# Attention 2: moving a weight group's transfers behind three swaps, and the slots at which its quarters are split

## The diff under test

The four transfers of weight group 1 are issued after the swaps of stages 0, 1 and 2 instead of before them. For every group the four quarters are split at slots 4, 6, 8 and 10 of the 16 slots of a group, instead of 1, 4, 7 and 10 (ScalarE's part in that slot, VectorE's at the end of the next one). The amounts moved and computed stay the same.

```diff
-    SPLIT_AT = {1: 0, 4: 1, 7: 2, 10: 3}
+    SPLIT_AT = {4: 0, 6: 1, 8: 2, 10: 3}
...
                 for dst, src in group_weights(m, dram, g):
                     sp.dma_start(dst, src).then_inc(self.w_loaded, 16)
 
-            load_weights(1)
             for P in range(self.STAGES):
                 slot = P - 3
+                if slot == 0:
+                    load_weights(1)
                 if slot > 0 and slot % (PAIRS * NB) == 13 and slot // (PAIRS * NB) < KV - 2:
                     load_weights(slot // (PAIRS * NB) + 2)
                 self.sp_swap(sp, P)
```

## The computation

```python
x = x + layernorm(attention_1(layernorm(x)))              # 4 x 256 tokens, 256 wide, 16 heads of 16
h = rmsnorm(layernorm(x), ln1_w)
q = rope((h @ Wq).reshape(B, S, 32, 128))                  # attention 2: 32 heads of 128
k = rope((h @ Wk).reshape(B, S, 4, 128)); v = (h @ Wv).reshape(B, S, 4, 128)
attn = softmax(causal(q @ k.T / sqrt(128)))                # each k, v head serves 8 query heads
x2 = layernorm(x) + (attn @ v).reshape(B, S, 4096) @ Wo
# then a router over 32 experts and a shared expert, top 8, layernorm, and the sum with x
```

## The kernel as it stood

| what | value |
| --- | --- |
| median of 3 runs (lowest, highest) | 948.74 us (947.99, 953.07) |
| the profiled execution: its own time, its span | 950.87 us, 948.8 us |
| PE (TensorE matmul) busy | 867.5 us, 91% |
| DVE (VectorE) busy | 616.5 us, 65% |
| ACT (ScalarE) busy | 570.5 us, 60% |
| POOL (GpSimd) busy | 455.9 us, 48% |
| DMA queue q1 | 61.41 MB, 22.2% of 16 engines |
| mean granted clock of TensorE | 0.97 of full speed |

### One profiled run, no edit

The page is one execution under the profiler, slowest core; times in us unless marked ns, Lnnn a source line. Parts: engine busy times, 40 slices in busy tenths (PEclk is TensorE's granted clock), DMA queues, the critical chain, the costliest instruction groups (busy, mean ns, idle before and its releaser), DMA issues. The chain is left out here.

```text
span 948.8 us, 18792 instructions
## 1 busy us (share of the span) xinstructions
PE 867.5 (91%) x6108; PEld 802.1 (85%) x6108; DVE 616.5 (65%) x1620; ACT 570.5 (60%) x1570; POOL 455.9 (48%) x486
## 2 busy tenths in 40 slices
PE   5799998767999999999999999978999999999994
PEld 4699897657999998999899999867888888888884
DVE  5456667647787787778777777755444544544546
ACT  6788888656766766667666667654333333433333
POOL 3743334357867766777776777720222222221221
PEclk9799999978999999999999999997999999999998
DMA  7001000131114111421111111200433333333321
GB/s 234 1 1 46 22 23 1 59 93 39 35 46 142 38 45 35 114 66 46 34 46 35 46 45 36 51 1 18 144 116 116 114 98 115 101 114 116 112 82 45
DMA packets 50246, 63.34 MB, mean 67 GB/s; under 512 B 5728, under 2 KB 36064, under 8 KB 50176
## 3 DMA queue, kind: packets, MB, share of 16 engines
q1 hardware_dynamic: 49088, 61.41, 22.2%
q10 hardware_dynamic: 1088, 1.05, 0.3%
HBM read 41.86 MB, written 1.18 MB: 45 GB/s over the span
## 5 line engine op out<-in xcount | busy, mean ns | idle before, releaser
L639 POOL TENSOR_TENSOR b_prob<-b_prob,b_rsum 128x256 f32<-128x256 f32 (+1 forms) x128 | 104.7, 839 | 108.3 <-DVE b_rsum L621 108.3
L73 PE MATMUL banks<-act_t,b_w 128*128 128x256 f32 (+1 forms) x392 | 129.3, 330 | 3.9 <-DVE b_work L1194 2.8
L74 PE MATMUL banks<-act_t,b_w 128*128 128x256 f32 (+1 forms) x392 | 127.2, 324 | 0.0
L75 PE MATMUL banks<-act_t,b_w 128*128 128x256 f32 (+1 forms) x392 | 127.0, 324 | 0.0
L1955 ACT ACTIVATE moe_hid<-banks 128x512 fp32r<-128x512 f32 x66 | 39.5, 598 | 124.1 <-DVE banks L2046 124.1
L1355 ACT ACTIVATE b_prob<-banks,b_negmax 128x128 f32<-128x128 f32 (+1 forms) x256 | 103.6, 416 | 13.3 <-DVE b_negmax L1342 12.9
L2039 DVE TENSOR_TENSOR moe_gated<-banks,moe_share 128x512 f32<-128x512 f32 x66 | 45.6, 691 | 85.0 <-PE banks L75 80.9
L1211 ACT ACTIVATE b_qt<-b_work 128x512 fp32r<-128x512 f32 x64 | 40.5, 632 | 97.5 <-POOL b_work L1206 97.5
L639 POOL TENSOR_TENSOR a_prob<-a_prob,a_rsum 128x256 f32<-128x256 f32 x64 | 52.0, 834 | 82.2 <-DVE a_rsum L621 82.2
L1206 POOL TENSOR_TENSOR b_work<-b_work 128x512 f32<-128x512 f32 x64 | 86.7, 1355 | 9.2
L1202 POOL TENSOR_TENSOR b_work<-b_work,rope_t 128x512 f32<-128x512 f32 x64 | 84.2, 1315 | 8.2 <-DMA b_work<-b_work 8.2
(11 more groups left out here) (237 smaller groups left out, 3026.0 us busy)
## 6 DMA issues: line engine op xcount, KB each, us to landing
b_work<-b_work SPq DMA_DIRECT2D x128, 128.0 KB, 2.3
moe_share<-gates SPq DMA_DIRECT2D x32, 512.0 KB, 3.6
b_w_raw<-in_b_wq SPq DMA_DIRECT2D x4, 1024.0 KB, 5.5
b_w_raw<-in_b_wo SPq DMA_DIRECT2D x4, 1024.0 KB, 9.6
a_src_t<-act_t SPq DMA_DIRECT2D x5, 512.0 KB, 2.9
moe_w_raw<-in_wg SPq DMA_DIRECT2D x16, 128.0 KB, 2.2
moe_w_raw<-in_wu SPq DMA_DIRECT2D x16, 128.0 KB, 2.3
moe_w_raw<-in_wd SPq DMA_DIRECT2D x16, 128.0 KB, 2.3
```

Of the source, the lines that this page charges most:

```text
L73: nc.tensor.matmul(out, w_lo, m_hi, start=start, stop=False, skip_group_check=skip)
L74: nc.tensor.matmul(out, w_hi, m_lo, start=False, stop=False, skip_group_check=skip)
L75: return nc.tensor.matmul(out, w_hi, m_hi, start=False, stop=stop, skip_group_check=skip)
L639: last = self.m.nc.gpsimd.tensor_tensor(rows, rows, rsum[:, :, t:t + 1].to_broadcast([PART, 2, width]), ALU.mult)
```

## On the chip

The edit hardly moved the run time (-0.41%).

| what | before | after |
| --- | --- | --- |
| median of 20 runs (lowest, highest) | 948.26 us (945.86, 953.22) | 944.33 us (941.16, 948.63) |
| the profiled execution: its own time, its span | 950.87 us, 948.8 us | 944.55 us, 942.5 us |

The ratio is 0.9959, with a 95% interval of 0.9948 to 0.9970: the changed kernel is 3.9 us faster (2.8 to 4.9 us by the interval), or 0.41%. The forecast was 5.6 us.

The account below looks back on a forecast made before the run. At the entry of attention 2 TensorE was taken to wait for the first rotated queries, held by a swap queued behind weights; then GpSimd's chain. Gain 5.0 + 1.0 - 0.4 = 5.6 us, to 943.1 us, range 940.6 to 945.7 us.

Parts of the forecast that it names:

- The swap comes first and GpSimd starts 5.2 us earlier: Entry of attention 2: the first swap no longer queues behind 2.3 MB of weights; GpSimd starts at about 190.7 us, not 195.95.
- The swap of stage 3 is caught behind the weights and limits this to 5.0 us: Weights occupy the queue from about 195 to 206 us; swap 3 lands near 207 us, so the gain there is 5.0 us.
- The first split leaves the opening and the rotation beside it gets faster, 1.0 us: Before the k transpose at 223.63 us: VectorE's 1.92 us part leaves, GpSimd's rotation returns from 2.38 to 1.33 us.
- Denser splits give back 0.4 us: Four splits in seven slots instead of ten may cost 0.4 us of the gain.
- The case that the forecast held likeliest, faster by over 0.5%: Whole kernel: faster by over 0.5%, chance 0.69; within 0.5% had 0.28, slower by over 0.5% 0.03.

## Review

### Why the forecast had the right direction and too large a size

The main cause of the 3.9 us is that the exchange of the first query tile between partition halves (the swap) is issued ahead of 2.3 MB of weights and no longer lands only when they do: GpSimd's first rotation starts 8.14 instead of 10.61 us after the start of attention 2, and 6.65 instead of 11.55 us in another pair of executions. A smaller cause is that VectorE's part of the first split no longer runs beside GpSimd's rotation of stage 4, which is 1.1 us of the way to the k transpose of the second batch. With the splits moved alone the kernel took 948.07 us against 948.58 us of before, with the transfers moved as well 944.82 us in the same set of runs: the move of the transfers is worth 3.3 us there. That full DMA engines hold the swap beside the weights, and not only its place in the queue, is shown weakly: issued from ScalarE's own queue while the weights were in flight, it still landed about when they did, and the first rotation started after 10.70 us.

With the transfers moved alone it took 947.10 us, so the two halves alone add up to 2.0 us where both together gave 3.8 us. The intervals of these runs (0.002 of the time either way for each half) do not resolve the 1.8 us between. In the one trace of the transfers moved alone the k transpose came 2.8 us later, counted from the start of attention 2, than in the changed kernel at low clock. Of this 1.1 us was the rotation beside the split, and 1.7 us a later rotation of stage 3, whose swap stood behind weights that left 0.3 us later and of which the last transfer took 1.3 us longer. ScalarE also stood 3.52 us there for the last weight transfer, at the first split; that wait lay beside the path, as ScalarE then waited 1.57 us more for GpSimd. With the transfers moved and the first split only one slot later than in the kernel before, ScalarE did not wait, no split stood beside that rotation, and the ratio was 0.9948 (0.9926 to 0.9971), on a level with the change's 0.9959 (0.9948 to 0.9970).

**The swap comes first and GpSimd starts 5.2 us earlier: right in kind, wrong in how often it is worth that.** The forecast took ScalarE's raw tile at 188.1 us from the one trace of before, in which TensorE ran the entry of attention 2 at full clock. Between two traces at full clock the first rotation comes 4.9 us earlier (11.55 to 6.65 us after the start of attention 2). Of this, 0.9 us may not be the change's: in that trace of before the last weight transfer took 9.6 us, in the other 8.4 us, and the first rotation came 0.9 us earlier there. Of eight traces of six kernels only these two had full clock there; six had a granted clock of 0.50 to 0.74 at 184 to 188 us, that is 1.2 GHz for much of the time. TensorE had been idle for 2.3 us between the two attentions in all eight. In the kernel before, the low clock costs nothing: the late tile's swap lands when the weights end anyhow (10.61 us). In the changed kernel nothing hides it, and it costs 1.5 us (8.14 instead of 6.65 us). So at low clock the gain is 2.5 us. The same holds further on, at the rotation of stage 3, where the forecast had 5.0 us: 4.9 us at full clock (27.56 to 22.66), 3.2 us at low clock (26.79 to 23.63). This term is the one that was too large. The Trainium skill, TensorE: Matmul & The Clock Gate, Part 1, says that the activity monitor runs free of the kernel, so that one kernel shows different numbers of slow matmuls at its start from run to run. The traces show the same in the middle of a kernel: the changed kernel had 0.57 in one and 1.00 in the other.

**The swap of stage 3 is caught behind the weights and limits this to 5.0 us: the wait is there, and its size varies.** It held GpSimd for 0.26 us in one trace of the changed kernel and 0.80 us in the other, for 1.53 us with the first split one slot later than in the kernel before, and for 3.97 us with the transfers moved alone. The weights left at 196.1 to 197.4 us, not at 195 us, because SyncE issues them behind stage 2's swap.

**The first split leaves the opening and the rotation beside it gets faster, 1.0 us: right.** From the rotation of stage 3 to the k transpose both traces of before took 11.7 us and both of the change 10.5 us, 1.2 us less, and the rotation fell from 2.38 to 1.26 us. The other four kernels agree: 11.55 us where the split stands beside the rotation, 10.5 us in the three where it does not. The Trainium skill, GPSIMD Engine Reference, Specifications, states that GpSimd shares its SBUF interfaces with VectorE and contends with VectorE instructions that have two SBUF inputs; the split is one, and the trace agrees.

**Denser splits give back 0.4 us: not seen.** From the k transpose of the second batch to that of the last, the copies on ScalarE lie 372.53 and 372.19 us apart in the traces of before and 372.25 and 371.56 us in those of the change. Inside a group of weights the lead shrinks and returns: between the first traces of the two kernels it was 5.30 us at the second batch, 4.57 us at the fifth and 5.56 us at the sixth. The lead then stayed until the end of attention 2, as TensorE is busy nearly all the time there.

**The sum.** The measured 944.33 us lies inside the forecast's range of 940.6 to 945.7 us, but 1.2 us above its middle. By the traces the opening is 6.1 us shorter between executions at full clock (39.23 to 33.14 us) and 4.4 us shorter between those at low clock (38.47 to 34.11 us). The second, the commoner case, lies inside the timed interval of 2.8 to 4.9 us; the forecast's 5.6 us does not. The case that the forecast held likeliest, faster by over 0.5%, did not come either: the gain is 0.41%. How often an untraced execution has the low clock was not measured, so the 0.5 us between 4.4 and 3.9 us stays open; two traces of each kernel are few, when one weight transfer alone differs by 1.2 us between two of them.

### What to carry to other kernels

A transfer that nothing needs for a while should be issued behind the small one that the next engine is waiting for. Then compute its landing (issue plus 10 to 11 us for 2.3 MB here) against the places where something next waits: the next small transfer behind it on the queue, and its own first consumer. Not every new wait costs: here ScalarE's 3.52 us lay beside the path, while the swap behind the weights lay on it; only following the path back from the end tells them apart. Where a wait is shortened, look at what it had hidden: here a slow entry of TensorE cost nothing as long as the weights took longer, and 1.5 us of the first rotation's start afterwards. A gain read from one trace holds for the clock and the transfer times of that trace; a second trace of the kernel before shows its first query tile 1.3 us later and its last weight transfer 1.2 us shorter.

### What the runs showed of the hardware that was not expected

The granted clock at the same place of the same kernel was 1.00 in one execution and 0.57 in another, for both kernels. The same 1 MB weight transfer took 9.6 us in one execution of the kernel before and 8.4 us in another. A swap of 2 x 128 KB issued from a queue of its own while the weights were in flight landed in 3.4 and 3.9 us, against 2.2 us alone and 4.4 and 4.9 us on the weights' own queue in a similar place: another queue did not keep it clear of them.
